# Constant products in TensorE's waits, and attention by pairs of heads, in a four-layer gated cross-attention kernel

### Which function is being tuned?

```python
x = x + tanh(g_xattn[n]) * Ln_xattn(layernorm(x), ctx_768, ...)
x = x + tanh(g_ffn[n]) * Ln_ffn(layernorm(x), ...)
```

### What was edited?

A helper `keep` issues n products of the constants `ones_b` and `ident_b`, 128x128x128 in bf16, into a PSUM bank that nothing reads at the time. They are put into TensorE's list at waits and stage ends from layer 1 on: at the end of l1_qkv, l2_qkv (8 each), l3_qk (24) and l3_ffn (10, and 40 ahead of its first tile); in every `layer_norm` stage (12, 10 and 8 round its waits, then 12 or 6); at the end of `experts` (10) and, in f2_experts alone, 36 ahead of the wait for the first combined output; in l2_null (8) and l3_rows (10); between the steps of l3_topk (16 at a time), l3_films and f3_main; and in the last four iterations and at the end of `attention`.

`attention` is rewritten by pairs of heads. The scores of both heads are issued one behind the other on different partitions, and the mixes of both alternate chunk by chunk into the two halves of one bank. GpSimd scales the exponentials, which ScalarE did before; ScalarE instead copies the second head's transposed chunks, and VectorE the first's. A head's scores fill one bank; in l1 the 13 keys beyond 512 are multiplied for all heads at the start of the stage, and VectorE copies them and takes their peaks before anything else. In the masked layer VectorE writes the negated masked scores into the buffer of the exponentials itself. The transposes lag the scores by two pairs, the mix by three and the projection by four.

The added lines of the diff, cut to the helper, its places in the general stages, and the order of the new attention:

```diff
+def keep(c, pe, bank, n):
+    for _ in range(n):
+        pe.matmul(c.psum[:, bank, 0:P], c.ones_b[:, :], c.ident_b[:, :], start=True, stop=True)
...
+                keep(c, pe, i % BANKS, idle.get(i, 0))
+            if tail:
+                if len(tiles) >= BANKS:
+                    pe.wait_ge(*was_taken(len(tiles) - BANKS))
+                keep(c, pe, len(tiles) % BANKS, tail)
...
+        @block.tensor
+        def _(pe):
+            keep(c, pe, 7, 12)
+            pe.wait_ge(var_ready, 1)
+            keep(c, pe, 7, 10)
+            pe.wait_ge(std_ready, 1)
+            keep(c, pe, 7, 8)
+            if dst_t is None:
+                pe.wait_ge(normed, rows)
+                keep(c, pe, 7, 12)
+            else:
+                keep(c, pe, 7, 6)
...
+                        if e == 2 and FT == 1:
+                            keep(c, pe, 1, 36)
...
+            keep(c, pe, 0, 10)
...
+def attention(c, name, a, heads, keys, chunks, w_out, masked, finish, last_values):
+    PR = heads // 2
+    LONG = min(keys, BANK)
+    REST = keys - LONG
+    full = len(chunks)
+    RING_X = a.exp.shape[1] // 2
+    TURNED, MIXED, OUT = (5, 6), 7, 4
+    TO_TURN, TO_MIX, TO_PROJECT = 2, 3, 4
+    freed_of = lambda peak, exp_ready: peak if masked else exp_ready
...
+            def score(p):
+                if p >= 2:
+                    pe.wait_ge(freed_of(peak, exp_ready), 2 * p - 2)
+                for h in range(2):
+                    r = 64 * h
+                    pe.matmul(score_at(2 * p + h), a.q_t[r:r + 64, p, :], a.k_t[r:r + 64, p, 0:LONG],
+                              start=True, stop=True).then_inc(scores, 1)
...
+                for h in range(2):
+                    pe.wait_ge(attn, 2 * p + h + 1)
+                    for n in range(full):
+                        lo = n * width
+                        last = pe.transpose(c.psum[0:width, TURNED[h], n * S:(n + 1) * S],
+                                            a.exp[:, 2 * (p % RING_X) + h, lo:lo + width], c.ident[0:S, 0:S])
+                    last.then_inc(turned, 1)
...
+                    for h in range(2):
+                        r = 64 * h
+                        last = pe.matmul(c.psum[r:r + 64, MIXED, 0:S], a.v[0:w, n, 2 * p + h, :],
+                                         a.exp_t[p % 2][0:w, h, n, :], start=(n == 0), stop=(n == full - 1))
...
+            for i in range(PR + TO_PROJECT):
...
+                if i == 0:
+                    if REST:
+                        for h in range(heads):
+                            r = 64 * (h % 2)
+                            at = (h // 2) * REST
+                            last = pe.matmul(c.psum[0:S, (OUT, MIXED)[h % 2], at:at + REST], a.q_t[r:r + 64, h // 2, :],
+                                             a.k_t[r:r + 64, h // 2, LONG:keys], start=True, stop=True)
+                        last.then_inc(rest_made, 1)
+                if i == 1:
+                    if REST:
+                        pe.wait_ge(rest_took, 1)
+                    for (lo, hi), rows, lhs, rhs, start, stop in last_values[1]:
+                        last = pe.matmul(c.psum[0:rows, OUT, lo:hi], lhs, rhs, start=start, stop=stop)
...
+                if TO_TURN <= i < PR + TO_TURN:
+                    turn(i - TO_TURN)
+                if TO_MIX <= i < PR + TO_MIX:
+                    mix(i - TO_MIX)
+                if i == PR:
+                    pe.wait_ge(exp_ready, heads)
+                if i >= PR:
+                    keep(c, pe, 0, 8)
+                if i >= TO_PROJECT:
+                    last = project(i - TO_PROJECT)
+            keep(c, pe, 0, 10)
+        @block.gpsimd
+        def _(pool):
+            for p in range(PR):
+                pool.wait_ge(inverted, p + 1)
+                for h in range(2):
+                    x = a.exp[:, 2 * (p % RING_X) + h, 0:keys]
+                    pool.tensor_scalar(x, x, a.rsum[:, 2 * p + h:2 * p + h + 1], 1.0, ALU.mult, ALU.mult)\
+                        .then_inc(attn, 1)
...
+            def take_turned(p):
+                act.wait_ge(turned, 2 * p + 2)
+                if p >= 2:
+                    act.wait_ge(mixed, p - 1)
+                act.activation(a.exp_t[p % 2][:, 1], c.psum[0:width, TURNED[1], 0:full * S]
+                               .rearrange("p (n s) -> p n s", s=S), ACT.Copy).then_inc(act_took, 1)
...
+            def peaks(p):
+                for h in range(2):
+                    i = 2 * p + h
+                    dve.wait_ge(scores, i + 1)
+                    if masked:
+                        if p >= RING_X:
+                            dve.wait_ge(turned, i - 2 * RING_X + 1)
+                        dve.tensor_tensor_reduce(out=a.exp[:, 2 * (p % RING_X) + h, 0:keys], in0=score_at(i),
+                                                 in1=a.mask, scale=-1.0, scalar=3.0e38, op0=ALU.add, op1=ALU.min,
+                                                 accum_out=a.peak[:, i:i + 1]).then_inc(peak, 1)
...
+            if REST:
+                dve.wait_ge(rest_made, 1)
+                rest = a.rest.rearrange("p (q h) r -> p h q r", h=2)
+                for h in range(2):
+                    last = dve.tensor_copy(rest[:, h], c.psum[0:S, (OUT, MIXED)[h], 0:PR * REST]
+                                           .rearrange("p (q r) -> p q r", r=REST))
+                dve.tensor_reduce(a.rest_peak, a.rest, AX.X, ALU.max, negate=True).then_inc(rest_took, 1)
+                dve.wait_ge(rest_took, 1)
...
+                 spare=output_bias, func=ACT.Exp, tail=8)
...
+        @block.tensor
+        def _(pe):
+            keep(c, pe, 7, 8)
...
+            dve.memset(a.exp[:, :, KEYS:], 0.0).then_inc(null_set, 1)
...
+    matmul_stage(c, "l3_ffn", tiles, norms=[(rows, a.z)], needs=needs, func=ACT.Gelu, spare=output_bias, then=ACT.Sqrt,
+                 idle={0: 40, 2: 6}, tail=10)
```

More of the change, by code:

```diff
@@ L1410, in layer2_ffn, with score_at @@
     experts(c, "f2_experts", router, F, ACT.Gelu, False, expert_at, lambda e: (c.landed["f2"], 16), 2 * E)
[L1413 to L1422, removed]
-    width = chunks[0][1]
[L1424 to L1439, removed]
+def attention(c, name, a, heads, keys, chunks, w_out, masked, finish, last_values):
[3 more added lines that the diff above has]
+    full = len(chunks)
+    width = chunks[0][1]
+    RING_X = a.exp.shape[1] // 2
+    TURNED, MIXED, OUT = (5, 6), 7, 4
+    TO_TURN, TO_MIX, TO_PROJECT = 2, 3, 4
+    freed_of = lambda peak, exp_ready: peak if masked else exp_ready
+    def score_at(i):
+        return c.psum[0:S, i % 4, 0:LONG]
+    with c.stage(name, "chain", "scores", "rest", "rest_took", "peak", "exp", "inverted", "attn", "turned",
+                 "dve_took", "act_took", "mixed", "o_taken", "projected", "added", "filled", "fill_took") as (
+            block, (linked, scores, rest_made, rest_took, peak, exp_ready, inverted, attn, turned, dve_took, act_took,
+                    mixed, o_taken, projected, added, filled, fill_took)):
@@ L1499, in _ @@
                     act.wait_ge(peak, i + 1)
-                    if i >= RING_X:
-                        act.wait_ge(turned, i - RING_X + 1)
-                    bias = a.peak[:, 2 * i:2 * i + 1]
+                    if p >= RING_X and not masked:
+                        act.wait_ge(turned, i - 2 * RING_X + 1)
+                    x = a.exp[:, 2 * (p % RING_X) + h, 0:keys]
+                    bias = a.peak[:, i:i + 1]
                     if masked:
[L1504 to L1517, removed]
+                        act.activation(x, x, ACT.Exp, bias=bias, scale=-1.0, accum_out=a.sum[:, i:i + 1])\
+                           .then_inc(exp_ready, 1)
@@ L1542, in invert @@
[L1542 to L1551, removed]
-                    dve.wait_ge(mixed, i - 1)
-                bank = c.psum[:, TURNED[i % 2], :]
-                last = dve.tensor_copy(a.exp_t[0:width, i % 2, 0:full, :],
-                                       bank[0:width, 0:full * S].rearrange("p (n s) -> p n s", s=S))
-                for n in range(full, len(chunks)):
-                    w = chunks[n][1]
-                    last = dve.tensor_copy(a.exp_t[0:w, i % 2, n, :], bank[0:w, n * S:(n + 1) * S])
-                last.then_inc(taken, 1)
@@ L1570, in _ @@
+            for i in range(PR + TO_PROJECT):
+                if i < PR:
+                    peaks(i)
+                if 1 <= i <= PR:
                     invert(i - 1)
-                if TO_TURN <= i < heads + TO_TURN:
+                if TO_TURN <= i < PR + TO_TURN:
                     take_turned(i - TO_TURN)
-                if i > TO_MIX:
-                    take_mixed(i - TO_MIX - 1)
+                if i >= TO_MIX and i < PR + TO_MIX:
+                    take_mixed(i - TO_MIX)
             dve.wait_ge(projected, 1)
@@ L1687, in layer2_xattn @@
     a.v = wk.take(len(chunks), HEADS, 64)
-    a.exp = wk.take(4, KEYS, rows=S)
-    a.neg = wk.take(4, KEYS, rows=S)
-    a.exp_t = wk.take(2, len(chunks), S)
```

(6 more changed lines are left out.)

189 lines of the change are left out of this document (103 added, 86 removed).

### Where does the old version spend its time?

One profiled execution on the slowest core, in us unless ns is written; L12 is line 12 of the kernel. 1 busy time (PEld: TensorE's weight loads), 2 busy tenths in 40 slices (PEclk: granted clock), 3 DMA queues, 4 the chain that ended last, 5 costly groups with the idle time before them and its releaser, 6 DMA issues. The chain is left out here.

```text
span 509.5 us, 6635 instructions; the slowest of 8 cores (472.8 to 509.5 us)
## 1 busy us (share of the span) xinstructions
PE 401.5 (79%) x2035; PEld 273.7 (54%) x2035; DVE 307.5 (60%) x1234; ACT 212.7 (42%) x481; POOL 44.8 (9%) x73
## 2 busy tenths in 40 slices
PE   1875669975989889999979998999999486266822
PEld 1542348853978773456869983323556363152711
DVE  4788948986859997353349854930366453915043
ACT  1469678833783923362141013101555342211521
POOL 1043138600000000000000000000000000500000
PEclk9767579997799999995589996555899775557656
DMA  8992040199336666000002999400000000000000
GB/s 194 348 346 62 21 147 2 45 324 332 147 121 223 236 238 259 1 1 0 0 1 74 311 385 361 189 0 0 1 1 0 3 0 1 0 1 1 1 0 8
DMA packets 6123, 55.81 MB, mean 110 GB/s; under 512 B 1112, under 2 KB 1512, under 8 KB 2632
## 3 DMA queue, kind: packets, MB, share of 16 engines
q1 hardware_dynamic: 6088, 55.40, 31.5%
HBM read 55.29 MB, written 0.10 MB: 109 GB/s over the span
## 5 line engine op out<-in xcount | busy, mean ns | idle before, releaser
L1237 PEld LDWEIGHTS psum<-xn_t,slots 128*128 128x128 f32 x544 | 72.0, 211 | 1.8
L1237 PE MATMUL psum<-xn_t,slots 128*128 128x100 f32 x544 | 71.9, 294 | 0.0
L1253 PE MATMUL psum<-slots,work 128*100 128x256 f32 x208 | 51.1, 389 | 5.0 <-DVE x L1315 1.8
L1889 DVE SCALAR_TENSOR_TENSOR work<-work 128x128 f32<-128x128 f32 x200 | 43.3, 284 | 0.1
L1253 PEld LDWEIGHTS psum<-slots,work 128*100 128x100 f32 x208 | 33.1, 170 | 15.6 <-issue 4.5
L1586 ACT ACTIVATE work<-psum 128x100 f32<-128x100 f32 (+5 forms) x41 | 17.2, 420 | 56.5 <-PE psum L196 56.1
L256 ACT ACT_TABLE_LOAD x20 | 25.7, 1283 | 25.7 <-PEq L93 25.5
L1532 DVE CUSTOM_DVE_ANT_0 work<-psum,xn_all_t 100x362 f32<-100x362 f32 x16 | 8.4, 532 | 37.7 <-PE psum L1448 37.7
L464 PE MATMUL psum<-work 128*128 128x361 f16 (+1 forms) x96 | 25.7, 432 | 5.5 <-DVE work L435 2.7
L196 PE MATMUL psum<-ctx,slots 128*128 128x361 f32 (+1 forms) x36 | 24.5, 808 | 3.7 <-PEq L93 3.7
L1448 PE MATMUL psum<-work 64*100 64x362 f32 (+2 forms) x64 | 23.0, 501 | 1.8 <-PEq L93 1.2
(11 more groups left out here) (386 smaller groups left out, 821.3 us busy)
## 6 DMA issues: line engine op xcount, KB each, us to landing
slots<-in_f_experts SPq DMA_DIRECT2D x8, 2048.0 KB, 12.0
slots<-in_f_experts SPq DMA_DIRECT2D x8, 1536.0 KB, 7.8
slots<-in_l SPq DMA_DIRECT2D x2, 2048.0 KB, 12.6
slots<-in_f SPq DMA_DIRECT2D x2, 2048.0 KB, 12.3
slots<-in_l SPq DMA_DIRECT2D x1, 4074.0 KB, 20.5
ctx_all_t<-in_l SPq DMA_DIRECT2D x1, 2496.0 KB, 20.2
ctx_all_t<-in_ctx_t SPq DMA_DIRECT2D x4, 541.5 KB, 9.3
slots<-in_w SPq DMA_DIRECT2D x1, 2048.0 KB, 22.3
```

The lines of the kernel that those rows point to most:

```text
L1237: last = pe.matmul(c.psum[:, bank, j * S:(j + 1) * S], w[:, k, (f0 + j) * P:(f0 + j + 1) * P], c.xn_t[:, k, :], start=(k == 0), stop=(k == ...
L1253: last = pe.matmul(c.psum[0:S, 6 + e % 2, 0:D], h[:, u % RING_H, j, :], w_down[:, f0 + j, :], start=(f0 + j == 0), stop=(f0 + j == FT - 1))
L1889: dve.scalar_tensor_tensor(self.junk[:, l % 2, :], V[:, j, :], 1.0, U[:, n, :], ALU.mult, ALU.mult, accum_out=c.ker[:, k, l:l + 1]).then_i ...
```

### How long did it take before?

| what | value |
|---|---|
| median of three runs | 512.5 us (512.22 to 512.9) |
| profiled execution | 511.25 us |
| its span, slowest core (core 3) | 509.5 us |
| spans of the eight cores | 507.2, 472.8, 475.1, 509.5, 496.1, 497.5, 485.7, 496.4 us |
| busy share of the span on core 3 | PE 79%, VectorE 60%, ScalarE 42%, GpSimd 9% |
| read from HBM | 55.29 MB, 109 GB/s over the span |

### What did the forecast say?

PE sets the dense stages and its clock sets PE, on the slowest core. Span 509.5 −23.4 −1.5 −9 +3 −10 = 468.6 us; with 1.75 outside the span and 1.25 to the median, 471.6, say 472; range 453 to 491.

### Faster or slower?

New time over old: 0.920, so faster.

The changed kernel takes 471.3 us (median of four, 469.7 to 472.9) against 512.7 us in the same comparison: ratio 0.920, 95% interval 0.913 to 0.927. That is faster by 41 us, and 0.7 us from the 472 that was forecast; the terms behind the forecast missed by more and cancelled, as the table further down shows. Times given here leave out executions in which some cores were disturbed, and rows of such an execution come from a core that was not; where that leaves a single execution, the text says so.

The account below looks back on a forecast made before the run.

Parts of the forecast that it names:

- l2_qkv: Layer three's cross-attention projections: products at its borders keep the clock up, 54.5 to 31.1 us, −23.4; 0 if one core falls.
- f1_experts: Low stretch behind f1_ln goes, with products in f1_ln's waits: −1.5 us, bounds −1.8 and 0.
- l1_attn: Layer two's attention by pairs: 25 us at full clock, about 37.5 at low; 29 taken, −9, bounds −13 and −0.5.
- l2_attn: Layer three's attention by pairs: late first GpSimd scaling idles PE about 3 us, clock falls; 40 us, +3, bounds 33 and 49.
- tail: All after layer three's attention, 110.7 us: products raise the clock, at most 22 us; −10 taken, bounds −15 and +4.
- the mix in alternating column groups took 3.07 us for twenty at the low clock … so I halve it to 1.54: In l1_attn, a pair's twenty mixes were priced at 1.54 us at full clock, within 4.7 us per pair.
- asks for the drop: Start of l1_attn: PE waits for VectorE's copy and peaks of the 13 extra keys, inviting a clock drop.
- ScalarE loses its 9.2 us of scaling, but it wasn't the bound: In l2_attn, moving the scaling off ScalarE frees 9.2 us there, but ScalarE was not the bound.
- VectorE's waits hide the 36: In f2_experts, 36 added products (2.4 us) are hidden by VectorE's waits at full clock.
- both low to their ends: Rival: l1_attn and l2_attn stay at low clock to their ends, 37.5 and 49 us; whole 489; chance 0.15.
- the third: Rival: first scaling in time or clock survives; l1_attn 25, l2_attn 33, tail −14; whole 457; chance 0.20.
- the first: Rival: l2_qkv still at low clock on a core, 54.5 us; whole 494; chance 0.13.

Follow-up runs that it names:

- e3: Changed kernel without the 10 constant products at the end of f1_experts and the 8 of l2_null: 490.8 us.
- e10: Kernel before with only ten constant products at the end of f1_experts and eight in l2_null: 490.2 us.
- e1: Changed kernel plus one tiny plain GpSimd instruction right behind the partition all-reduce in l2_qkv: 458.3 us, a single execution.
- e2: Changed kernel plus 60 constant products ahead of l2_attn's first transposes, GpSimd as it was: 460.9 us.
- e8: Changed kernel with the scaling of the exponentials moved from GpSimd back to ScalarE, still by pairs: 468.3 us.
- e7: Changed kernel plus the tiny early GpSimd instruction behind the all-reduce, without constant products from l2_ln_out on: 467.6 us.
- e5: Changed kernel with an empty keep, so attention by pairs and no constant products in layers 1 to 3: 497.7 us.
- e9: Changed kernel plus early GpSimd instruction, f2_experts' products moved and cut to 32, f3_ln's last 12 dropped, without the 8 in each attention's last four iterations: 451.4 us.

### Why was the prediction right, and where it was not?

Terms of the sum, on the slowest core's profiled execution (core 3 before, core 1 after), in us:

| term | predicted | measured |
|---|---|---|
| l2_qkv | −23.4 | −23.2 (54.5 to 31.3) |
| f1_experts | −1.5 | −1.7 (46.0 to 44.3) |
| l1_attn | −9 | −13.3 (38.1 to 24.8) |
| l2_attn | +3 | +6.2 (36.9 to 43.1) |
| tail | −10 | −7.4 (110.7 to 103.3) |
| all else | 0 | +1.0 |
| sum | −40.9 | −38.4 |

That the total came within 1 us is partly luck. l1_attn missed by 4.3 us one way, l2_attn, the tail and the rest by 6.8 the other; what is left is 2.5 us on the profiled execution, and it was the slowest of the four.

*l2_qkv* went as said, in size and cause: e3 takes the 18 products away, and the stage is 54.7 us or more on every core; e10 gives them alone, and it is 31.1 us on every core.

*l1_attn*: the direction was right, the term was mis-sized (just beyond its bound of −13, and for core 3's 38.1 us; five cores of eight had 27.5), and two of its steps failed. "the mix in alternating column groups took 3.07 us for twenty at the low clock … so I halve it to 1.54": the old kernel's last twenty mixes run head after head, so that row is no price of alternation. One head's ten at full clock, on core 1 of the kernel before; then alternated, at full clock on core 1 of the changed kernel, with the transposes before them:

```profile
233.36 1.07 PE L1467 MATMUL psum<-q_tmp,work 105*64 105x100 f32 x10
```

```profile
234.95 1.14 PE L1473 MATMUL psum<-ident,work 100*105 100x100 f32 x10 [0.41 <-issue]
236.02 1.09 PE L1485 MATMUL psum<-work 105*64 105x100 f32 x20
```

Twenty take 1.09 us, what ten took alone; ten transposes 1.14, not 1.40. A pair costs 1.11 + 1.14 + 1.09 + 0.63 = 4.0 us for the 4.7 of the sum. The Trainium skill ("TensorE: Matmul & The Clock Gate", Part 3) says that small products in distinct column groups of the array run concurrently; the row shows two at the price of one. The second: the wait for the 13 keys "asks for the drop". PE did not wait, since VectorE was done with them (223.98) while PE was still at the second pair's scores; on five of eight cores the clock fell within 0.2 us of the stage's start, ahead of that wait, and was back 6.8 us later. What brought it down is not shown.

*l2_attn*: the step that counted was right. GpSimd's first scaling came 7.6 us into the stage (7 to 8 said), PE idled 4.03 us (about 3 said), the clock fell on all eight cores and stayed low for 7 to 27 us. e1 and e2 show it to be the cause. The sizes were off at both ends: at full clock the stage takes 27.9 us, not 32, and on three cores it stayed low for 27.3 us, so that the slowest core had 43.1 where 40 was taken. The Trainium skill ("GPSIMD Engine Reference", § 2.1) states about 6 us for the first call of freshly loaded code; here 7.3 us lay between the all-reduce's end and the next instruction in e1, and the measured number is the one to use.

"ScalarE loses its 9.2 us of scaling, but it wasn't the bound" priced the move at nothing. By pairs it is worth something: e8 gives the scaling back to ScalarE, and both attentions get 4 to 6 us longer, in part by PE's waits and in part by the clock. For the old order by single heads no run tests it. What GpSimd's help was worth was left out of the sum; what its first instruction cost was in it.

*The tail*: −7.4 for −10. e7 puts the products' worth at 5 to 11 us, by the core. "VectorE's waits hide the 36" failed: they stand behind the third expert, at the low clock by then on five of eight cores (2.97 us on core 1), and f2_experts got longer there, 15.4 to 17.0 us. f3_ln got 0.9 us longer, for the 0.8 priced.

None of the four rivals happened. l2_qkv kept its clock on every core, the attentions were not both low to their ends, and the tail did not get longer. Of the third (all high) l1_attn came true. e3 shows what the first would have cost: 490.8, for the 494 given.

What stays open: why the low stretch in l2_attn lasted 27.3 us on three cores and 6.8 us on core 5, with the same instructions. The length of PE's idle time ahead of it does not order them: 4.27 us on core 3 gave 13.7 us, 3.67 on core 7 gave 23.9. And e5's l2_attn (33.3 to 37.2 us) is shorter than the changed kernel's (34.1 to 43.2) though its clock fell as well. The products in it account for 1.7 us of that (e9); e3, which has them, had 34.0 to 39.0 us. For l2_qkv it is open why three cores kept the clock with 2.0 us of idle PE before it, and whether the 18 products work by making the gap short or by what they are.

### What carries over to other kernels?

A wait of TensorE can cost more by the dense stretch behind it than by its own length; here 2.0 us ahead of l2_qkv cost 23 on five cores of eight. Look first for a few microseconds of idle PE in front of a stage that PE bounds, and fill those: 18 products did over half of the work of some 900 here. Put products where PE is idle before the clock falls, and nowhere that PE is the bound. When an engine is given work it did not do before in a stage, look up how late its first instruction came elsewhere in the trace, and let a tiny one pay that beside other work.

### What did the runs show of the hardware?

The first plain GpSimd instruction behind a partition all-reduce has "issue" before it and no releaser. It started 6.6 to 7.8 us behind its pair of MODIFY_POOL_CONFIG where it was the first of a later stage (eight cores of each profile), and 6.6 to 10.6 us behind it as the tiny instruction beside l2_qkv's products. Mixes of 64 columns in alternating halves cost half of what they cost in one (20 in 1.09 us, 10 in 1.07). GpSimd's scaling of 100x362 beside VectorE took 571 ns in the mean, so 1.14 us for a pair, near the lower of the two bounds of the sum (1.0 and 2.7):

```profile
L1532 POOL TENSOR_SCALAR work<-work 100x362 f32<-100x362 f32 x16 | 8.9, 571 | 39.9 <-issue 21.1 <-DVE work L1594 18.8
```
